# Output projection ahead of the probability transposes in TensorE's order of a self-attention stage

**Trace summary.** One profiled execution on the slowest core, in us unless ns is written; L12 is line 12 of the kernel. 1 busy time (PEld: TensorE's weight loads), 2 busy tenths in 40 slices (PEclk: granted clock), 3 DMA queues, 4 the chain that ended last, 5 costly groups with the idle time before them and its releaser, 6 DMA issues.

```text
span 2387.0 us, 63756 instructions
## 1 busy us (share of the span) xinstructions
PE 2234.3 (94%) x24770; PEld 1827.7 (77%) x24771; DVE 1405.3 (59%) x2840; ACT 1146.8 (48%) x2617; POOL 653.5 (27%) x833
## 2 busy tenths in 40 slices
PE   8959999979979997999999979998999989989998
PEld 5638888856659996788888859996888866658998
DVE  5746666647753333666666655545666656774333
ACT  4755555436653332443444345445555536664332
POOL 2452222226632221111111110002222216652222
PEclk9979999989979998999999989998999999999999
DMA  7410000020031113000000010000000011011111
GB/s 225 81 19 16 16 16 16 16 75 29 26 92 58 59 57 130 2 2 2 2 2 2 2 37 1 0 0 20 16 16 14 16 49 51 28 39 52 59 56 41
DMA packets 78788, 85.88 MB, mean 36 GB/s; under 512 B 19940, under 2 KB 69681, under 8 KB 78417
## 3 DMA queue, kind: packets, MB, share of 16 engines
q1 hardware_dynamic: 57280, 43.64, 7.1%
q0 software_dynamic: 8368, 21.15, 2.5%
q10 hardware_dynamic: 12896, 17.64, 2.4%
HBM read 52.35 MB, written 21.40 MB: 31 GB/s over the span
## 4 chain that ended last, share of the span: by engine, by line
PE 85%; DVE 4%; ACT 2%; issue 1%; ACTq 1%; POOL 1%; DMA 0%; POOLq 0%; DVEq 0%; SPq 0%
PE ps_all L2222 3%; PE ps_all L2223 3%; PE ps_all L2221 3%; PE ps_all L1476 3%; PE ps_all L1448 3%; PE ps_all L1076 3%; PE ps_all L1060 3%; PE ps_all L1853 3%; PE ps_all L999 3%; PE ps_all L1000 3%; PE ps_all L1001 3%; PE ps_all L1046 2%; PE ps_all L2246 2%; PE ps_all L2248 2%; PE ps_all L2247 2%; PE ps_all L2231 2%
## 5 line engine op out<-in xcount | busy, mean ns | idle before, releaser
L1241 POOL TENSOR_TENSOR s_kx<-s_qkt,const 128x512 f32<-128x512 f32 x128 | 131.5, 1048 | 448.6 <-ACT s_qkt L1171 448.6
L392 POOL TENSOR_TENSOR a_probs<-a_probs,a_sm 128x1024 f32<-128x1024 f32 x32 | 60.9, 1902 | 375.9 <-DVE a_sm L387 375.9
L1599 POOL TENSOR_TENSOR c_kx<-c_qkt,const 128x512 f32<-128x512 f32 x128 | 130.5, 1036 | 112.2 <-ACT c_qkt L1542 111.9
L2221 PE MATMUL ps_all<-f_wh,f_xh 128*128 x396 | 154.9, 391 | 5.6 <-DVE f_xl L2369 5.6
L2222 PE MATMUL ps_all<-f_wh,f_xl 128*128 x396 | 149.2, 377 | 0.0
L2223 PE MATMUL ps_all<-f_wl,f_xh 128*128 x396 | 149.2, 377 | 0.0
L2364 DVE SCALAR_TENSOR_TENSOR f_h<-ps_all,rstd,f_act_g 128x688 f32<-128x688 f32 x66 | 61.7, 934 | 143.4 <-PE ps_all L2223 129.1
L1942 ACT ACTIVATE self_w<-ps_all,a_q_bias 128x256 f32<-128x256 f32 x128 | 53.7, 471 | 187.9 <-PE ps_all L1787 187.9
L1153 ACT ACTIVATE s_xh<-ps_all 128x512 fp32r<-128x512 f32 x64 | 38.3, 599 | 198.6 <-PE ps_all L987 198.6
L2246 PE MATMUL ps_all<-f_dh,f_hh 128*128 x396 | 117.5, 297 | 3.9 <-DVE f_hl L2379 3.9
L2285 ACT ACTIVATE f_act_g<-ps_all,rstd 128x688 f32<-128x688 f32 x66 | 55.2, 837 | 131.9 <-PE ps_all L2223 131.9
(11 more groups left out here) (319 smaller groups left out, 7409.3 us busy)
## 6 DMA issues: line engine op xcount, KB each, us to landing
s_v_swap<-s_v_own SPq DMA_DIRECT2D x128, 68.0 KB, 2.1
f_x_in<-x_sorted SPq DMA_DIRECT2D x66, 128.0 KB, 2.0
x_res<-x_sorted SPq DMA_DIRECT2D x66, 128.0 KB, 2.1
x_sorted<-x_res POOLq DMA_DIRECT2D x1, 4224.0 KB, 17.4
l_rows<-in_x SPq DMA_DIRECT2D x32, 128.0 KB, 4.5
x_res<-in_x SPq DMA_DIRECT2D x32, 128.0 KB, 8.4
x_res<-x_back SPq DMA_DIRECT2D x1, 3584.0 KB, 14.5
l_rows<-in_ctx SPq DMA_DIRECT2D x32, 64.0 KB, 6.1
```

The lines of the kernel that those rows point to most:

```text
L1241: ins = nc.gpsimd.tensor_tensor(kx[:, p % 2, c], qkt[:, p % 2, 2 + c].rearrange("p (b k) -> p b k", b=2).unsqueeze(2) .broadcast_to([P, 2, ...
L1599: ins = nc.gpsimd.tensor_tensor(kx[:, p % 2, b], qkt[:, p % 2, 1, b * S:b * S + S].unsqueeze(1).broadcast_to([P, RH, S]), const[:, C_H8X:C ...
L2221: nc.tensor.matmul(bank, x_high, wh[:, w_at], start=(c == 0), stop=False)
```

**Starting point.**

| what | value |
|---|---|
| median of 3 runs | 2388.86 us (2387.19 to 2389.13) |
| the profiled execution: its time, its span | 2388.86 us, 2387.0 us |
| busy share of the span, TensorE / VectorE / ScalarE / GpSimd | 94% / 59% / 48% / 27% |
| chain that ended last, TensorE's share | 85% |
| the self-attention stages in the span | about 165 to 505 us and 1630 to 1970 us |
| 230 to 280 us, TensorE / VectorE / ScalarE / GpSimd busy | 50.00 / 34.64 / 26.20 / 11.57 us of 50 |
| granted clock there | 1.00 |
| ScalarE's idle time before the copy of the next tile's transposes (L1153), 298.25 and 308.41 us | 3.32 us each |

**Reference program.**

```python
x = rms_norm(hidden_states, ln_in_w)
mixed = jnp.where(vm, x @ v_qkv, x @ l_qkv)
q, k, v = jnp.split(mixed, 3, axis=-1)
q, k, v = (heads(q, NH, HD), heads(k, NH, HD), heads(v, NH, HD))   # NH 16, HD 16
q, k = apply_rotary(q, k, position_ids, l)
ctx = sdpa(q, k, v, causal=True)
ctx = ctx.transpose(0, 2, 1, 3).reshape(b, l, H)
attn_out = jnp.where(vm, ctx @ v_dense, ctx @ l_dense)
hidden_states = residual + attn_out
```

**Change tried.** In TensorE's loop of both self-attention stages, `dense(p - 2)` moves from behind `probs_t(p - 1)` to ahead of it. The other engines' programs stay as they are.

```diff
                     for p in range(PAIRS + 2):
                         if has(p):
                             scores(p)
+                        if has(p - 2):
+                            dense(p - 2)
                         if has(p - 1):
                             probs_t(p - 1)
-                        if has(p - 2):
-                            dense(p - 2)
                         if has(p + 2):
                             proj_qk(p + 2)
```

**Effect.** The edit cost 0.57% of the run time.

| | before | after |
|---|---|---|
| median | 2388.74 us (4 runs, 2387.19 to 2389.13) | 2402.43 us (4 runs, 2399.80 to 2403.66) |
| ratio | | 1.0057, 95% interval 1.004 to 1.0075 |
| profiled execution, span | 2387.0 us | 2398.7 us |

The changed kernel is 13.7 us slower by the medians, 11.7 us by the two profiled spans. First the steady state: the timeline of one iteration of the changed kernel (start us, duration us, engine, what), the place of the earlier trace rows. L1046 is the scores, L1060 the transposes of the probabilities, L1092 to L1094 the dense matmuls, L999 to L1001 the projection, L1179 ScalarE's copies.

What follows compares the result with a forecast made beforehand. TensorE was taken to set the pace, in the last iterations with the chain through the other engines. 3 us for steady iterations plus 6.5 us for the drain gave about 9 us: 2397.5 us, range 2390.5 to 2402.5.

Steps and rivals of the forecast that it cites:

- the main cause: Last iterations of both self-attention stages: no projection left to hide ScalarE's copies, so the values product comes later; 6.5 us.
- The order's own price: Values product later by 0.8 us in iterations 30 and 31 each, 1.6 us in 32: 3.2 us a stage.
- The missed step: Iteration 32: dense not before 495.82, transposes follow at 497.3, copies end at 499.1, values product 1.6 us later.
- The steady iterations: Some 56 iterations: dense and projection both start from a break in TensorE's stream, 0.05 us (0 to 0.09) each, 3 us.
- The way to the other side: Behind the scores: the 0.39 us gap is the transposes' own waits and hides behind the dense; 2376 us, faster 0.09.

**Why the prediction was right, and which of its steps missed.**

The prediction said about 9 us slower, 2397.5 us with a range up to 2402.5; the kernel took 2402.43 us, 13.7 us more, and 11.8 us more when measured again. The direction and the main cause held; two terms of the sum were mis-sized, one up and one down. That the time lies within the range is in part luck: it does so by 0.07 us.

**The main cause: the last iterations of each self-attention stage, from iteration 30 on, 10.4 of 11.7 us in the profiled spans.** There no projection stands between the transposes of the probabilities and the values product that needs them, so the copies of the transposes, done by ScalarE, hold TensorE up as soon as six dense matmuls go first. With the new order in iterations 30 to 32 alone the kernel became 9.1 us slower; with the new order in all iterations but these, 0.9 us, which its interval doesn't tell from nothing.

**The order's own price was forecast well.** The prediction had the values product come 0.8 us later in iterations 30 and 31 and 1.6 us in 32, 3.2 us a stage. Measured were 0.79 us in iteration 30 and in 31 (scores to product 4.13 us where it was 3.34) and, with the clock held up by filler matmuls, 1.63 us in iteration 32 (3.28 where it was 1.65). With both orders so filled, the last iterations take 23.8 and 20.4 us: 3.4 us a stage, 6.8 in both, against the forecast 6.5.

**The missed step: iteration 32 was priced at TensorE's full clock.** In the profile of the changed kernel its step from the dense to the values product grew by 3.1 us in the first stage and not by 1.6. The transposes of the last tile used to run while TensorE waits for the low part of the tile before it; ahead of the dense matmuls there is now only idle time. The profile shows TensorE at work in 1.16 of the 3 us from 495 to 498 us, and then the granted clock fell from 2.4 to 1.2 GHz, an iteration earlier than before. When it falls isn't fixed: in the second measurement of the same kernel it fell in iteration 31 of one of the two stages, iteration 32 there ran at full clock, and the last iterations took 26.9 us all the same. Where it fell in iteration 32, the rest of the dense matmuls took 0.43 us each for 0.23, the transposes 1.72 us. Filling the waits with matmuls that nobody reads kept the granted clock at 1.00 and took 5.7 us off the last iterations of the two stages. Filler of the same kind takes 2.1 us off the order of before, whose last dense alone ran slow. The difference, 3.6 us, is what the change costs by the clock, and the sum had no term for it: 6.8 + 3.6 = 10.4 us. These sizes are from one profiled execution of each kernel; the medians, each against the kernel before of its own comparison, put the clock's share at 1.9 to 3.8 us.

The Trainium skill (TensorE: Matmul & The Clock Gate, section What's actually happening) describes a gate that depends on how busy the array has been recently, with the levels 1.2 and 2.4 GHz. The runs agree: the same dense matmuls take 0.43 us behind the waits of the last iterations and 0.23 us with these waits filled.

**The steady iterations cost half of what was forecast.** The prediction took 0.05 us in each of 56 for a second break in the stream of 512-column matmuls, 3 us; the chain shows 0.027, 1.5 us. These 1.5 us too many offset a part of the 3.6 us that the sum lacked. The break is there (steps of 0.34 and 0.31 us where 0.23 is usual), but a part comes back: with the dense matmuls and not the scores ahead of them, the eight transposes take 0.79 us from their first start to the next matmul, where they took 0.85.

**The way to the other side, a faster kernel at 2376 us, did not open.** It wanted the 0.39 us behind the scores, in which TensorE loads no weights, to belong to the transposes' waits. The gap is as long with the dense matmuls behind the scores, so the transposes are not its cause.

**Open:** with the new order in iteration 32 alone, ten executions fell in two groups 8 us apart, of which the one profiled, with iteration 32 at full clock, belongs to the faster; no trace of the slower one exists. Their mean granted clocks differ (0.960 to 0.964 in the slower six, 0.965 to 0.969 in the faster four), but the clock's share of the 8 us isn't known. Nor is it known why the clock falls in one execution in iteration 31 and in another in 32. In the comparison of the spans, the parts ahead of, between and behind these stretches differ by 0.5 and 1.1 us less and 1.3 us more; none was followed up.

**What to carry to other kernels.**

When work is reordered in a software pipeline, price the steady iterations and the last ones (the drain of the pipeline) apart: a producer that may run late while there is filling work behind it ends up on the chain when that work runs out, once per stage. In the drain, put what another engine still has to process first, and what only needs TensorE behind it. And look at the granted clock in the stretches behind the waits that a change opens there; here a row of waits of up to 1 us each was enough to make the matmuls behind them take 0.43 us for 0.23.

**What the runs showed of the hardware that was not expected.**

- The granted clock fell with no single TensorE wait longer than about 1 us: in the changed kernel after a stretch with 1.16 of 3 us at work, made of several short waits. When it fell was not fixed: with the new order in the last iterations alone it fell within iteration 31 in one stage, and in iteration 32 in the other. With the new order in iteration 32 alone, another stretch with 1.16 of 3 us at work was followed by 3 us at full clock.
- Filler matmuls that nobody reads, put into waits, paid in a kernel that does nothing else differently: 2385.24 us against 2388.69, ratio 0.9983 (0.9974 to 0.9993), 1.2 and 0.9 us less in the last iterations of the two stages. The other 1.3 of the 3.4 us were not placed.
